# Sixteen groups of graph layers on one core: a second buffer for transposed inputs, constants on another queue, and another order of turns

## The chip, the cores and the metric

The kernel runs on one core of a Trainium2 chip. A core has TensorE (PE, matmuls), VectorE (DVE), ScalarE (ACT), GpSimd (POOL) and SyncE (SP, which here only issues DMAs). Each engine takes its instructions in the order of the program and waits at semaphores. The time is the device time of one execution in microseconds (us).

## The reference, cut to what matters

Two graph layers run over 64 graphs of 128 nodes with 128 features. The first is an attention over edges in hyperbolic space, the second a two-layer perceptron on every pair of connected nodes.

```python
x_t = logmap0(x, C)
left, right = x_t @ att_w[:D], x_t @ att_w[D:]
att = jax.nn.sigmoid(left[:, :, None] + right[:, None, :] + att_b) * adj
x_local = logmap(x[:, :, None, :], x[:, None, :, :], C)
support_t = jnp.einsum('bij,bijd->bid', att, x_local)
L0 = expmap(x, support_t, C)
x = _layernorm(x + L0)

hi = jnp.einsum('bsh,hk->bsk', x, W1[:H])
hj = jnp.einsum('bsh,hk->bsk', x, W1[H:])
h = jax.nn.relu(hi[:, :, None, :] + hj[:, None, :, :] + b1)
y = _layernorm(jnp.einsum('bijk,kl->bijl', h, W2) + b2) * gamma + beta
L1 = jnp.einsum('bij,bijh->bih', adj, y)
x = _layernorm(x + L1)
```

About 3% of the entries of adj are ones, so the second layer is computed for the edges alone.

## The kernel before, in words

The 64 graphs are taken in 16 groups of four (GB = 4), so that a tile is 128 partitions x 512 elements. In the first layer everything is pairwise on such tiles. `logits_raw` (bank<-wlr,xts) multiplies transposed x by the attention weights. `turn_rows`, `spread_rows`, `gram` and `spread_logits` lay row values out over all pairs and form the inner products. ScalarE takes logs and exponentials (esig, lnd, lnn, lse, uw, w, l), VectorE clips and combines, and GpSimd multiplies 128 x 512 tiles (q2e, w, dl, wt) and runs long chains on 128 x 4 tiles (`cols_1`, `cols_2`, `rows_1` to `rows_4`). `with_x_m` and `with_x` apply the weights wt to x.

For the second layer the edges of a graph are numbered: `ranks_in_row` counts them inside a row from the transposed adjacency, `offsets` and `ranks_before` add those of earlier rows (bank<-dgb,trib), and `mask_ranks` on VectorE keeps the numbers in vt_all. `distance` (ACT, absd) and `row_hot` (DVE, si) make a one-hot matrix that says which row an edge belongs to, and `row_ranks` (PE) with `col_hot` (DVE, sj) make the one for its column. Edges come in five tiles per group: tile 0 holds 64 edges of each of the four graphs beyond their first 512, tiles 1 to 4 hold 512 edges of one graph. For each tile, `gather` (PE, bank<-si,tb and bank<-sj,tb) picks hi + hj, `relu` (ACT, ht) follows, `second` (PE, bank<-b2k,onesb and bank<-w2c,ht) applies W2, `keep_y` (ACT, z), `squares` (ACT, sq, with the sums ss) and `inv_std` (ACT, lnv and rstd) take the norm, `turn_hot` (PE) and `row_hot_t` (DVE, sit) scale the turned one-hot matrix by it, `add_rows` (PE, bank<-z,sit) sums over rows, and `gamma_out` (DVE, osb) scales the sum. `turn_x1`, `tables`, `rest1` and `rest2` prepare the tables (tb) that gather reads; the matmul of `tables` is bank<-w1c,x1t. `finish_1` to `finish_3` (POOL, fin), `finish_a`, `finish` and `finish_b` (fbns, ftiny, fo) end a group.

The order of all this is written out by hand. Each engine has a `body` that is called for one turn after the other. In a turn, letters stand for groups: a is the newest, b the one before it, and so on, so a group is worked on in four or five turns at once with three other groups. What one engine has in its `body` is its order, and semaphores (one per step, named in GROUP_STEPS and BATCH_STEPS) tie the engines together. For x there are two copies in DRAM: x_n by rows, kept on chip for all groups in x_all, and x_t transposed, of which only the current group is on chip, in xts. The transposed adjacency is in adjt (read by `ranks_in_row` on PE and by `weights_2` on POOL), the other in adjs. SyncE issues all loads, in the order adjs, xts, x_all, adjt:

```python
            def load_x(g):
                if g > 0:
                    sp.wait_ge(sem["d2"], g)
                    sp.wait_ge(sem["lr"], g)
                    sp.dma_start(xts[:, :], grp(x_t, g)).then_inc(sem["xt_loaded"], 16)
```

where d2 is `gram` of the group before and lr its `logits_raw`.

Of the kernel before, what the change touches and what calls it, by code (L numbers as in the profile page):

```python
# [22 lines left out]
NB = 64  # L23
N = 128
# [28 lines left out]
I32 = mybir.dt.int32  # L53
AX_X = mybir.AxisListType.X
# [3 lines left out]
GROUP_STEPS = """loaded adj_loaded adjt_loaded xt_loaded lr sqx x2 x2m lpn pn pcl at1 at2 xcol lrc rowsb rowst_ps rowst d2 bj_ps  # L58
# [5 lines left out]
ONCE_STEPS = "const_a const_b const selb w2sum w2c b2c ones badr nall okn flag".split()  # L64
# [3 lines left out]
def two_graph_layers(nc, x_n, x_t, adj_n, adj_t, att_w, att_b, W1, b1, W2, b2, gamma, beta,  # L68
                     c_f32, c_fp16, c_sel, out, groups=NG):
    with ExitStack() as ctx:  # L70
# [11 lines left out]
        vt_all = sb("vt_all", [128, NB * N], FP16)  # L82
# [40 lines left out]
        xts = sb("xts", [128, W])  # L123
        adjt = sb("adjt", [128, W])
        adjs = sb("adjs", [128, W])
        adjth = adjt[:, :].bitcast(BF16)
# [35 lines left out]
        self_ = z[0:PARTS * ROWS, 0:2, :].rearrange("k s t -> k (s t)").bitcast(FP16)  # L162
# [18 lines left out]
        g_x1, g_x1t, g_hi, g_hj = xts[:, 0:128], xts[:, 128:256], xts[:, 256:384], xts[:, 384:512]  # L181
        g_h, g_z, g_sq, g_o = qe[:, 0:128], qe[:, 128:256], qe[:, 256:384], qe[:, 384:512]
        g_adj, g_adjt, g_rows, g_out = adjs[:, 0:128], adjt[:, 0:128], sqx[:, 0:128], fo[:, 0:128]
# [90 lines left out]
        def _(sp):  # L274
            sp.dma_start(grp(x_all, 0), grp(x_n, 0)).then_inc(sem["loaded"], 16)
            sp.dma_start(cf[:, :], c_f32).then_inc(sem["const_a"], 16)
            sp.dma_start(wlr[:, :], att_w).then_inc(sem["const_a"], 16)
            sp.dma_start(attb[:, :], att_b.partition_broadcast(128)).then_inc(sem["const_a"], 16)
            sp.dma_start(xts[:, :], grp(x_t, 0)).then_inc(sem["xt_loaded"], 16)
            sp.dma_start(adjt[:, :], grp(adj_t, 0)).then_inc(sem["adjt_loaded"], 16)  # L280
# [3 lines left out]
            sp.dma_start(w1c[:, :], W1).then_inc(sem["const"], 16)  # L284
            sp.dma_start(b1c[:, :], b1).then_inc(sem["const"], 16)
            sp.dma_start(w2[:, :], W2).then_inc(sem["const"], 16)
            sp.dma_start(b2b[:, :], b2.partition_broadcast(128)).then_inc(sem["const"], 16)
            sp.dma_start(gab[:, :], gamma.partition_broadcast(128)).then_inc(sem["const"], 16)
            sp.dma_start(beb[:, :], beta.partition_broadcast(128)).then_inc(sem["const"], 16)
# [8 lines left out]
            def load_x(g):  # L298
                if g > 0:
                    sp.wait_ge(sem["d2"], g)  # L300
                    sp.wait_ge(sem["lr"], g)
                    sp.dma_start(xts[:, :], grp(x_t, g)).then_inc(sem["xt_loaded"], 16)
                    sp.dma_start(grp(x_all, g), grp(x_n, g)).then_inc(sem["loaded"], 16)

            def load_adjt(g):
                if g > 0:
                    sp.wait_ge(sem["w1"], g)
                    sp.wait_ge(sem["rk"], g)
                    sp.dma_start(adjt[:, :], grp(adj_t, g)).then_inc(sem["adjt_loaded"], 16)

            def body(a):
                if a is not None:
                    load_adj(a)
                    load_x(a)
                    load_adjt(a)

            run_groups(sp, body, 0)
# [17 lines left out]
        def _(pool):  # L335
# [11 lines left out]
            def weights_2(g):  # L347
                pool.wait_ge(sem["w0"], g + 1)
                pool.wait_ge(sem["adjt_loaded"], 16 * g + 16)
                tt(w1[:, :], w0[:, :], adjt[:, :], ALU.mult).then_inc(sem["w1"], 1)  # L350
# [146 lines left out]
            def body(a, b, c, d):  # L497
                if b is not None:
                    hold(b)
                    weights_1(b)  # L500
                    weights_2(b)
                    weights_3(b)
                if a is not None:
                    cols_1(a)
                if d is not None:
                    finish_1(d)
# [10 lines left out]
                if b is not None:  # L517
# [4 lines left out]
                    h_part(b)  # L522
                if a is not None:
                    keep_x2(a)
# [5 lines left out]
        def _(act):  # L530
            fn = nc.scalar.activation

            nc.scalar.preload_act_table_set("natural_log_exp_and_others")
            act.wait_ge(sem["ones"], 2)
# [26 lines left out]
            def l0_atanh(g):  # L561
# [3 lines left out]
                if first(g):  # L565
                    bf16_selectors()
# [114 lines left out]
            def distance(g, k):  # L681
                q = TILES * g + k
                if not isinstance(q, int):
                    q = act.to_reg(q)
                act.wait_ge(sem["mid"], g + 1)
# [9 lines left out]
            def relu(g, k):  # L695
                q = TILES * g + k
                act.wait_ge(sem["e_hps"], q + 1)
# [43 lines left out]
            def body(a, b, c, d, e):  # L741
                if b is not None:
                    l0_esig(b)
                    l0_lnd(b)
                if c is not None:
                    distance(c, 1)
                if d is not None:
                    inv_std(d, 1)
                if b is not None:
                    l0_logs(b)  # L750
                if d is not None:
                    squares(d, 2)
                    keep_y(d, 2)
                    relu(d, 3)
# [874 lines left out]
```

## Time and profile before

| | us |
|---|---|
| median of three runs | 574.29 (573.57 to 577.75) |
| the profiled execution | 572.57, of which span 570.8 |
| PE busy in the span | 500.5 (88%) |
| DVE, ACT, POOL busy | 468.2 (82%), 442.6 (78%), 308.8 (54%) |
| granted TensorE clock, mean | 0.977 |
| from the start to the second tables (83.40) | 83.4 |
| twelve turns, tables to tables (83.40 to 471.57) | 388.2 |
| the rest (to 570.8) | 99.2 |

The profiled execution's time is 1.8 us more than its span and 1.7 us below the median. Turns are counted here from one `tables` of PE to the next. In the long middle part every turn holds the same instructions. Busy time is not a bound by itself: matmuls overlap in the record, and a DVE or POOL instruction that is held up after its start counts as busy.

### The profile page before, as it was taken

The numbers are of one execution on the slowest core, as the hardware profiler recorded it, in microseconds if no ns is written. First come the engines' busy times: TensorE is split into PE (matmuls) and PEld (weight loads), VectorE is DVE, ScalarE is ACT, GpSimd is POOL, SyncE is SP. The second block draws the span as 40 slices with busy tenths as digits, with TensorE's granted clock in tenths as the row PEclk, the third lists the DMA queues.
The fourth block names the chain that finished last, engine by engine and source line by source line (L and its number), as shares of the span: only waits on it lengthen the run. The fifth ranks groups of instructions, "written<-read, shape, count | busy, mean of one in ns | idle before, by whom it ended". The sixth has DMA issues, their size and how long they took to land.

```text
span 570.8 us, 13394 instructions
## 1 busy us (share of the span) xinstructions
PE 500.5 (88%) x3556; PEld 362.3 (63%) x3604; DVE 468.2 (82%) x1563; ACT 442.6 (78%) x1525; POOL 308.8 (54%) x884
## 2 busy tenths in 40 slices
PE   2464999999999999999999999999999999998892
PEld 1353677676766767666766667675676766675661
DVE  3657697998899889997997999998988999966624
ACT  3534897978889787977879797977978797988661
POOL 2356456574565646574564657475564657553202
PEclk9999999998999989998999999998998999999998
DMA  6110200112120201112120111212020111000001
GB/s 163 51 60 28 75 20 26 52 38 76 38 75 28 85 20 38 57 38 75 38 76 20 57 38 39 75 38 76 28 86 18 39 56 40 20 19 20 20 20 38
DMA packets 15403, 27.17 MB, mean 48 GB/s; under 512 B 2096, under 2 KB 2864, under 8 KB 15328
## 3 DMA queue, kind: packets, MB, share of 16 engines
q1 hardware_dynamic: 10720, 17.91, 10.3%
q10 hardware_dynamic: 4608, 8.39, 3.9%
q8 instruction: 30, 0.49, 0.4%
q14 instruction: 45, 0.37, 0.2%
HBM read 17.91 MB, written 4.19 MB: 39 GB/s over the span
## 4 chain that ended last, share of the span: by engine, by line
PE 41%; ACT 19%; DVE 15%; issue 12%; DMA 8%; SPq 2%; POOL 1%; POOLq 0%; ACTq 0%; DVEq 0%
PE bank L1492 8%; DMA xts<-x_t 7%; PE bank L1480 6%; PE bank L1413 6%; ACT sq L719 4%; PE bank L1490 3%; PE bank L1464 3%; PE bank L1363 3%; PE bank L1463 3%; PE bank L1306 2%; DVE fbns L1149 2%; PE bank L1478 2%; DVE sj L1114 2%; ACT ht L701 2%; ACT w L624 2%
## 5 line engine op out<-in xcount | busy, mean ns | idle before, releaser
L719 ACT ACTIVATE sq<-bank 128x128 f32<-128x128 f32 x288 | 75.6, 277 | 24.1 <-PE bank L1480 23.3
L1464 PE MATMUL bank<-sj,tb 128*128 128x64 bf16 (+1 forms) x383 | 89.2, 295 | 1.8 <-issue 1.3
L1480 PE MATMUL bank<-w2c,ht 128*128 128x128 f32 x576 | 88.8, 297 | 0.0
L1463 PE MATMUL bank<-si,tb 128*128 128x64 bf16 (+1 forms) x368 | 82.6, 289 | 1.4 <-ACT tb L678 0.6
L1480 PEld LDWEIGHTS bank<-w2c,ht 128*128 128x128 f32 x576 | 73.0, 197 | 16.5 <-issue 14.6
L1492 PE MATMUL bank<-z,sit 128*128 128x128 f32 x512 | 74.1, 288 | 0.0
L1492 PEld LDWEIGHTS bank<-z,sit 128*128 128x128 f32 x512 | 61.9, 191 | 7.7
L692 ACT ACTIVATE absd<-ch,mid_all 128x512 f16<-128x512 f16 x64 | 46.6, 729 | 24.0 <-DVE si L1105 23.9
L1123 DVE TENSOR_TENSOR sit<-bank,rstd 128x512 f32<-128x512 bf16 (+1 forms) x80 | 50.4, 630 | 11.6 <-ACT rstd L729 8.0
L719 ACT ACTIVATION_READ_ACCUMULATOR sq<-bank 128x1 f32 x288 | 59.9, 208 | 0.0
L701 ACT ACTIVATE ht<-bank,b1c 128x512 f32<-128x512 f32 (+1 forms) x80 | 51.7, 646 | 4.6 <-PE bank L1464 4.6
L1114 DVE TENSOR_TENSOR sj<-bank,ch 128x512 bf16<-128x512 f32 (+1 forms) x80 | 50.4, 630 | 5.6 <-PE bank L1437 4.9
L350 POOL TENSOR_TENSOR w<-w,adjt 128x512 f32<-128x512 f32 x16 | 20.7, 1291 | 59.0 <-ACT w L624 59.0
L709 ACT ACTIVATE z<-bank 128x512 f32<-128x512 f32 (+1 forms) x80 | 45.0, 562 | 6.9 <-PE bank L1480 6.9
L1131 DVE TENSOR_TENSOR osb<-bank,gab 128x128 f32<-128x128 f32 x64 | 18.4, 288 | 34.0 <-PE bank L1492 34.0
L484 POOL TENSOR_TENSOR fin<-beb,deg_all 128x512 f32<-128x512 f32 x16 | 16.7, 1044 | 51.3 <-DVE fo L1165 51.3
L1464 PEld LDWEIGHTS bank<-sj,tb 128*128 128x128 bf16 x384 | 31.5, 100 | 19.5 <-issue 2.9
L1463 PEld LDWEIGHTS bank<-si,tb 128*128 128x128 bf16 x384 | 32.3, 101 | 18.0 <-issue 3.3
L1490 PEld LDWEIGHTS bank<-z,sit 64*128 64x128 f32 x128 | 19.2, 188 | 36.7 <-DVE sit L1123 24.0
L345 POOL TENSOR_TENSOR q2e<-lnd,lse 128x512 f32<-128x512 f32 x16 | 20.7, 1292 | 35.8 <-issue 28.0
L1490 PE MATMUL bank<-z,sit 64*128 64x128 f32 x128 | 31.5, 326 | 9.8 <-DVE sit L1123 9.7
L1413 PE MATMUL bank<-w1c,x1t 128*128 128x256 f32 x128 | 33.4, 405 | 5.5 <-ACT x1t L662 5.5
(215 smaller groups left out, 1369.6 us busy)
## 6 DMA issues: line engine op xcount, KB each, us to landing
x_all<-x_n SPq DMA_DIRECT2D x16, 256.0 KB, 3.6
xts<-x_t SPq DMA_DIRECT2D x16, 256.0 KB, 3.1
adjt<-adj_t SPq DMA_DIRECT2D x16, 256.0 KB, 2.7
adjs<-adj_n SPq DMA_DIRECT2D x16, 256.0 KB, 2.8
x_all<-x1s ACTq DMA_DIRECT2D x16, 256.0 KB, 2.3
out<-fo ACTq DMA_DIRECT2D x16, 256.0 KB, 2.0
ch<-c_fp SPq DMA_DIRECT2D x1, 336.0 KB, 6.8
cf<-c_f SPq DMA_DIRECT2D x1, 192.0 KB, 2.7
```

The costliest lines, as they stand in the source:

```text
L692: last = fn(absd[:, :], iota_e[:, 0:T], ACT.Abs, bias=bt(mid_all, GB * g + k - 1, 1), scale=-1.0)
L701: fn(ht[:, 0:w], h_ps[:, 0:w], ACT.Relu, bias=b1c[:, :]).then_inc(sem["e_ht"], 1)
L709: fn(z[:, s, 0:128 * chunks(k)], y_ps[:, 0:128 * chunks(k)], ACT.Copy).then_inc(sem["e_z"], 1)
L719: last = fn(sq[:, cut(n)], y_ps[:, cut(n)], ACT.Square, accum_out=ss[:, s, n:n + 1])
L1114: tt(sj[:, s, 0:w], vg_ps[:, 0:w], rank_tail if k == 0 else rank_main, ALU.is_equal).then_inc(sem["e_sj"], 1)
L1123: tt(sit[:, s, 0:128 * C].rearrange("p (c n) -> p c n", c=C), sit_ps[:, 0:128 * C].rearrange("p (c n) -> p c n", c=C), rstd[:, s, 0:C].uns ...
L1413: last = mm(tab_ps[half][:, 256 * u:256 * u + 256], x1t[:, cut(2 * half + u)], w1c[:, :], start=(u == 0), stop=(u == 1))
L1463: mm(h_ps[:, cols_], tb[:, u, n, 0:128], si[:, s, cols_], start=(n == 0), stop=False)
L1464: last = mm(h_ps[:, cols_], tb[:, u, n, 128:256], sj[:, s, cols_], start=False, stop=(n == PARTS - 1))
L1480: last = mm(y_ps[:, cut(n)], ht[:, cut(n)], w2c[:, :], start=False, stop=(n == C - 1))
L1490: mm(o_ps, sit[half, 0, cut((k - 1) // 2)], z[half, 0, cut((k - 1) // 2)], start=True, stop=False)
L1492: last = mm(o_ps, sit[:, s, cut(n)], z[:, s, cut(n)], start=False, stop=(n == CH - 1))
```

## The change

- xts and adjt get two buffers each; group g uses buffer g % 2, with a semaphore for each buffer. The load of xts for group g now waits for `gram` and `logits_raw` of group g-2, that of adjt for `weights_2` and `ranks_in_row` of g-2. SyncE's order is adjs, adjt, xts, x_all, and it loads x_all as soon as `l0_sqx` of the group before has run.
- Ten loads of constants are issued from ScalarE's queue ahead of its first instruction, not from SyncE's. The selectors c_sel come as bits of bf16 straight into selb; the ScalarE copy selb<-z is gone.
- vt_all keeps four groups in place of sixteen, with a wait that keeps group g off the part of g-4.
- The bodies of PE, ACT and POOL are written in another order. DVE's stays as it is.

```diff
-        xts = sb("xts", [128, W])
-        adjt = sb("adjt", [128, W])
+        xts = [sb("xts0", [128, W]), sb("xts1", [128, W])]
+        adjt = [sb("adjt0", [128, W]), sb("adjt1", [128, W])]
...
-            sp.dma_start(self_, c_sel).then_inc(sem["const_b"], 16)
...
             def load_x(g):
                 if g > 0:
-                    sp.wait_ge(sem["d2"], g)
-                    sp.wait_ge(sem["lr"], g)
-                    sp.dma_start(xts[:, :], grp(x_t, g)).then_inc(sem["xt_loaded"], 16)
+                    sp.wait_ge(sem["sqx"], g)
                     sp.dma_start(grp(x_all, g), grp(x_n, g)).then_inc(sem["loaded"], 16)
+            def load_xt(g):
+                if g == 1:
+                    sp.wait_ge(sem["rowsb"], 1)
+                if g > 1:
+                    sp.wait_ge(sem["d2"], g - 1)
+                    sp.wait_ge(sem["lr"], g - 1)
+                if g > 0:
+                    sp.dma_start(xts[g % 2][:, :], grp(x_t, g)).then_inc(sem[f"xt_loaded{g % 2}"], 16)
...
+            act.dma_start(cf[:, :], c_f32).then_inc(sem["const_a"], 16)
+            act.dma_start(wlr[:, :], att_w).then_inc(sem["const_a"], 16)
...
+            act.dma_start(selb[:, :].bitcast(U16), c_sel).then_inc(sem["const_s"], 16)
...
-            def bf16_selectors():
-                act.wait_ge(sem["const_b"], 16 * 2)
-                act.wait_ge(sem["const"], 16 * 6)
-                fn(selb[:, :], self_, ACT.Copy).then_inc(sem["selb"], 1)
...
+                if g > 3:
+                    dve.wait_ge(sem["e_vg"], TILES * (g - 3))
+                tt(grp(vt_all, g % 4), rank_ps, adjs[:, :], ALU.mult).then_inc(sem["vt"], 1)
...
             def body(a, b, c, d):
-                if b is not None:
+                if c is not None:
+                    h_part(c)
+                if b is not None:
+                    keep_x2(b)
                     hold(b)
                     weights_1(b)
                     weights_2(b)
+                if a is not None:
+                    cols_1(a)
+                if b is not None:
                     weights_3(b)
-                if a is not None:
-                    cols_1(a)
```

In POOL's cycle only the last of these moves anything: `cols_1` of the newest group now stands ahead of `weights_3` (dl). The bodies of PE and ACT are shown by their instructions. Line numbers of the kernel after are up to 17 higher. First PE in the middle of the program, from the end of tile 2's `gather` to `second` of tile 2; before:

```order
L1464 MATMUL bank<-sj,tb 128x512
L1332 MATMUL bank<-selb,rowst 128x512
L1334 MATMUL bank<-rowst,selb 128x128 x4
L1437 MATMUL bank<-si,vt_all 128x512
L1450 MATMUL bank<-identb,si 128x128 x4
L1306 MATMUL bank<-wlr,xts 128x2 x4
L1478 MATMUL bank<-b2k,onesb 128x512
L1480 MATMUL bank<-w2c,ht 128x128 x4
```

and of the change:

```order
L1481 MATMUL bank<-sj,tb 128x512
L1480 MATMUL bank<-si,tb 128x512
L1481 MATMUL bank<-sj,tb 128x512
L1454 MATMUL bank<-si,vt_all 128x512
L1467 MATMUL bank<-identb,si 128x128 x4
L1452 MATMUL bank<-si,vt_all 128x64 x4
L1495 MATMUL bank<-b2k,onesb 128x512
L1497 MATMUL bank<-w2c,ht 128x128 x4
```

`logits_raw` (bank<-wlr,xts) has left this place, `spread_logits` (bank<-selb,rowst and bank<-rowst,selb) is ahead of `gather`, and the first `row_ranks` of the next group (128x64 x4) is in its place. `logits_raw` now stands between `turn_x1` and `tables`, the next stretch of PE, before:

```order
L1478 MATMUL bank<-b2k,onesb 128x512
L1480 MATMUL bank<-w2c,ht 128x128 x4
L1372 MATMUL bank<-cf,x1s 128x128 x4
L1450 MATMUL bank<-identb,si 128x128 x4
L1435 MATMUL bank<-si,vt_all 128x64 x4
L1413 MATMUL bank<-w1c,x1t 128x256 x4
```

and of the change:

```order
L1495 MATMUL bank<-b2k,onesb 128x512
L1497 MATMUL bank<-w2c,ht 128x128 x4
L1389 MATMUL bank<-cf,x1s 128x128 x4
L1467 MATMUL bank<-identb,si 128x128 x4
L1323 MATMUL bank<-wlr,xts 128x2 x4
L1430 MATMUL bank<-w1c,x1t 128x256 x4
```

Between `turn_x1` (bank<-cf,x1s) and `tables` (bank<-w1c,x1t) four small matmuls became four with 128x2 outputs. Next ACT, from a `relu` (ht) that `second` of tile 4 waits for to the copy x1t that `tables` waits for, before:

```order
L701 ACTIVATE ht<-bank,b1c 128x512
L692 ACTIVATE absd<-ch,mid_all 128x512
L624 ACTIVATE w<-qe 128x512
L612 ACTIVATE l<-ucl,one 128x512
L618 ACTIVATE l<-ucl,one 128x512
L662 ACTIVATE x1t<-bank 128x512
```

and of the change:

```order
L713 ACTIVATE ht<-bank,b1c 128x512
L745 ACTIVATE ftiny<-ftiny 128x4
L747 ACTIVATE ftiny<-ftiny 128x4
L702 ACTIVATE absd<-ch,mid_all 128x512
L632 ACTIVATE w<-qe 128x512
L737 ACTIVATE lnv<-ss,eps 128x4
L741 ACTIVATE rstd<-lnv 128x4
L620 ACTIVATE l<-ucl,one 128x512
L721 ACTIVATE z<-bank 128x512
L670 ACTIVATE x1t<-bank 128x512
L626 ACTIVATE l<-ucl,one 128x512
```

The four instructions ftiny, ftiny, lnv and rstd and the copy z came in ahead of x1t, and one of the two logs l went behind it. Earlier in ACT's turn, esig and lnd now stand ahead of the relu of tile 2, not behind it, and the relu of tile 0 ahead of the last distance, not behind it. The other moved place is PE at the very start, for group 0, before:

```order
L1306 MATMUL bank<-wlr,xts 128x2 x4
L1395 MATMUL bank<-inclb,adjt 128x128 x4
L1385 MATMUL bank<-tiny,cf 128x4
L1402 MATMUL bank<-dgb,trib 128x512
L1317 MATMUL bank<-identb,rowsb 128x128
```

and of the change:

```order
L1323 MATMUL bank<-wlr,xts 128x2 x4
L1412 MATMUL bank<-inclb,adjt 128x128 x4
L1402 MATMUL bank<-tiny,cf 128x4
L1334 MATMUL bank<-identb,rowsb 128x128
L1419 MATMUL bank<-dgb,trib 128x512
```

`ranks_before` (bank<-dgb,trib), which `mask_ranks` on DVE waits for, now follows `turn_rows` (bank<-identb,rowsb), which waits for GpSimd's chain; it is so in every group.

## Rows read from the trace of the kernel before

**Rows 1.** Busy time by stretch, each from `tables` to `tables`; then PEclk, DMA share, GB/s.

```profile
243.39:277.35 33.96, 31.33 (x223) 22.80 (x226) 29.48 (x97) 27.38 (x96) 19.20 (x56) 0.95 0.15 48
440.28:471.57 31.29, 29.88 (x222) 21.76 (x226) 29.22 (x97) 27.19 (x96) 19.21 (x56) 1.00 0.15 52
83.40:471.57 388.17, 367.34 (x2664) 265.64 (x2701) 349.33 (x1146) 327.60 (x1141) 230.98 (x661) 0.97 0.15 50
```

**Rows 2.** The same view, one single microsecond.

```profile
265.00:266.00 1.00, 1.00 (x5) 1.00 (x6) 1.00 (x1) 0.00 (x0) 1.00 (x2) 0.50 0.00 0
```

**Rows 3.** Timeline of PE: start, duration, instruction, idle time before and its releaser.

```profile
263.52 1.05 PE L1306 MATMUL bank<-wlr,xts 128*128 128x2 f32 x8 [1.16 <-DMA xts<-x_t]
446.43 0.48 PE L1490 MATMUL bank<-z,sit 64*128 64x128 f32 x2 [0.69 <-DVE sit L1123]
471.57 1.78 PE L1413 MATMUL bank<-w1c,x1t 128*128 128x256 f32 x7 [0.35 <-ACT x1t L662]
```

**Rows 4.** Timeline of DVE, one turn.

```profile
442.18 1.11 DVE L1165 TENSOR_SCALAR fo<-fin,fmv,ftiny 128x128 f32<-128x128 f32 x4
444.57 1.15 DVE L928 TENSOR_SCALAR tiny<-tiny 128x4 f32<-128x4 f32 x1
445.72 0.65 DVE L1123 TENSOR_TENSOR sit<-bank,rstd 128x512 f32<-128x512 bf16 x1
...
471.22 1.16 DVE L919 TENSOR_SCALAR tiny<-tiny 128x4 f32<-128x4 f32 x1
```

**Rows 5.** Timeline of POOL, the same turn.

```profile
443.43 1.04 POOL L484 TENSOR_TENSOR fin<-beb,deg_all 128x512 f32<-128x512 f32 x1 [1.61 <-DVE fo L1165]
444.43 1.27 POOL L363 TENSOR_TENSOR wt<-w,dl 128x512 f32<-128x512 f32 x1
...
471.09 1.27 POOL L355 TENSOR_TENSOR dl<-l 128x512 f32<-128x512 f32 x1
```

**Rows 6.** Timeline of ACT, the same turn.

```profile
456.90 0.60 ACT L709 ACTIVATE z<-bank 128x512 f32<-128x512 f32 x1 [0.45 <-PE bank L1480]
...
465.05 0.32 ACT L725 ACTIVATE lnv<-ss,eps 128x4 f32<-128x4 f32 x1
465.52 0.61 ACT L606 ACTIVATE uw<-ls 128x512 f32<-128x512 f32 x1
...
467.07 0.62 ACT L709 ACTIVATE z<-bank 128x512 f32<-128x512 f32 x1
...
470.24 0.71 ACT L618 ACTIVATE l<-ucl,one 128x512 f32<-128x512 f32 x1
470.92 0.60 ACT L662 ACTIVATE x1t<-bank 128x512 f32<-128x512 f32 x1
```

**Rows 7.** The chain of waits in the first 60 us: start, duration, what.

```profile
13.10 1.91 ACT selb L545
...
18.73 1.13 DVE den L955 x4
...
27.16 2.69 DMA adjt<-adj_t
...
53.57 3.46 PE bank L1413 x8
```

**Rows 8.** Timelines of DVE, then of PE, at the start.

```profile
11.18 0.69 DVE L1093 TENSOR_TENSOR vt_all<-bank,adjs 128x512 f16<-128x512 f32 x1
...
13.11 0.29 DVE L878 TENSOR_REDUCE w2s<-w 128x1 f32<-128x128 f32 x1 [0.64 <-DMA beb<-beta]
15.73 0.74 DVE L899 SCALAR_TENSOR_TENSOR b2k<-b2p,cf,b2k 128x128 bf16<-128x128 bf16 x2
...
14.41 0.29 PE L1317 MATMUL bank<-identb,rowsb 128*128 128x128 bf16 x1 [3.34 <-POOL rowsb L416]
21.70 1.87 PE L1306 MATMUL bank<-wlr,xts 128*128 128x2 f32 x8 [2.05 <-DMA xts<-x_t]
```

**Rows 9.** Timeline of PE near the end.

```profile
539.04 0.28 PE L1478 MATMUL bank<-b2k,onesb 3*128 3x256 bf16 x1 [0.91 <-ACT ht L701]
```

More of the change, by code:

```diff
@@ L684, in distance @@
                     q = act.to_reg(q)
+                if first(g) and k == 0:
+                    act.wait_ge(sem["const_b"], 16)
                 act.wait_ge(sem["mid"], g + 1)
@@ L696, in relu @@
                 q = TILES * g + k
+                if first(g) and k == 0:
+                    act.wait_ge(sem["const"], 16 * 6)
                 act.wait_ge(sem["e_hps"], q + 1)
@@ L793, in body @@
                     l0_atanh(a)
+                if c is not None:
+                    split2(c, 0)
+                    split2(c, 1)
                 if e is not None:
@@ L1305, in logits_raw @@
                 for u in range(GB):
-                    last = mm(lr_ps[:, 2 * u:2 * u + 2], xts[:, cut(u)], wlr[:, :], start=True, stop=True)
+                    last = mm(lr_ps[:, 2 * u:2 * u + 2], xts[g % 2][:, cut(u)], wlr[:, :], start=True, stop=True)
                 last.then_inc(sem["lr"], 1)
@@ L1321, in spread_rows @@
                 if first(g):
-                    pe.wait_ge(sem["selb"], 4)
+                    pe.wait_ge(sem["const_s"], 16)
                 for u in range(GB):
@@ L1345, in gram @@
                 for u in range(GB):
-                    last = mm(d2_ps[:, cut(u)], xts[:, cut(u)], xts[:, cut(u)], start=False, stop=(u == GB - 1))
+                    last = mm(d2_ps[:, cut(u)], xts[g % 2][:, cut(u)], xts[g % 2][:, cut(u)], start=False, stop=(u == GB - 1))
                 last.then_inc(sem["d2"], 1)
@@ L1524, in body @@
                     turn_hot(d, 3)
+                if a is not None:
+                    logits_raw(a)
                 if c is not None:
-                    row_ranks(c, 0)
                     tables(c, 0)
@@ L1549, in body @@
                 if c is not None:
+                    row_ranks(c, 2)
                     gather(c, 0)
@@ L1552, in body @@
                     with_x_m(b)
+                    with_x(b)
                 if c is not None:
-                    row_ranks(c, 2)
-                if b is not None:
-                    with_x(b)
+                    second(c, 0)
                 if a is not None:
                     turn_rows(a)
+                    ranks_before(a)
                 if c is not None:
-                    second(c, 0)
+                    gather(c, 1)
                     row_ranks(c, 3)
-                    gather(c, 1)
+                    turn_hot(c, 0)
+                if a is not None:
+                    spread_rows(a)
+                    gram(a)
+                if c is not None:
+                    second(c, 1)
+                if a is not None:
+                    spread_logits(a)
+                if c is not None:
+                    gather(c, 2)
+                    row_ranks(c, 4)
+                    turn_hot(c, 1)
+                if b is not None:
+                    row_ranks(b, 0)
+                if c is not None:
+                    second(c, 2)
+                    gather(c, 3)
             run_groups(pe, body, 3)
```

174 lines of the change are left out of this document (77 added, 97 removed).

## The prediction, made before the result was known

> **What bounds the kernel now.** I read the busy time by turn first, then the granted clock in single microseconds, then the idle times on PE, and last what DVE, POOL and ACT do at those places. The twelve turns between 83.40 and 471.57 take 388.17 us, so 32.35 each [rows 1]. They are of two kinds. Six take 33.1 to 34.0 us with a mean granted clock of 0.95, the other six 30.6 to 31.5 with 1.00; one of each kind is shown, and 6 x 33.4 + 6 x 31.3 gives the 388.2. In each slow turn there is one stretch of about 3.4 us in which TensorE has its lower level, 1.2 GHz, a granted clock of 0.50 [rows 2]. Each comes within 2.2 us after `logits_raw` began, which had stood idle for its load of xts; the longest of these waits, 1.16 us, is in the longest turn [rows 3]. Two-column matmuls follow the idle time there, so PE does little for two microseconds. In the turn at 440.28 PE didn't wait for xts at all, and it still took 31.29 us, no less than its neighbours of the same kind. So the wait for xts as such costs next to nothing: PE would have waited a little later anyway. What it costs is the lower clock, 2.1 us in half of the turns, 12 us in all.
>
> At the full clock the turn is held by a ring through all engines. PE is busy 29.88 of 31.29 us and waits at two places: 0.69 us for sit of tile 4 and 0.35 us for x1t [rows 3]. DVE is busy 29.22 us, but some of that is being held up. L919 and L928 work on 4 columns per partition and take 1.16 and 1.15 us, and each ends just when a POOL multiply of 1.27 us over 512 columns ends, dl at 472.36 and wt at 445.70 [rows 4, 5]. So two of these are worth about 1 us each per turn, and sit, which PE waits for, stands right behind L928. What starts wt is fin, which waits for fo on DVE: fo ends at 443.29, fin and wt take until 445.70, sit until 446.37. From the end of fo to the end of sit is 3.1 us, and nothing in the change shortens that. ACT is busy 27.19 us, but from the end of `second` of tile 1 (456.90) to x1t (end 471.52) it hardly stops: 14.6 us of ACT's own work lie on the way to `tables` [rows 6].
>
> **The second buffers.** xts is now asked for a turn ahead, so the wait of 0.2 to 1.16 us ahead of `logits_raw` goes entirely, and so do the 2.69 us for adjt in the first turn [rows 7]. adjt in the middle is never waited for. SyncE's order makes x_all of a group wait behind xts of the next one, which waits for the same `gram` as today: no later than now. vt_all's new wait asks for `row_ranks` of four groups back, done two turns ago: nothing. ScalarE no longer copies selb (1.91 us).
>
> **The new order, middle.** I follow one turn with today's durations.
> First the way through ACT. Ahead of x1t come lnv with rstd (465.05 to 465.52, so 0.47), the two ftiny of the same size (0.47), and z (0.48 to the next instruction); l (0.61) goes behind [rows 6]. That makes x1t about 0.8 us later, 0.7 with the small wait that the moved `logits_raw` takes out of this run. The 1.05 us of `logits_raw` [rows 3] now lie where PE would wait for x1t, and PE instead waits about 1 us for ht ahead of `second` of tile 2, since esig and lnd (some 0.5 us each) go ahead of that relu: neither more nor less. From `tables` to `add_rows` of tile 4 PE can save its 0.69 us of waiting and 0.2 us of `ranks_before`, moved on. By this way the turn is 31.3 + 0.7 - 0.9 = 31.1 us, and with x1t's 0.35 us hidden at best 30.9.
> Then the way through POOL. l (L618) ends 1.9 us later than now (0.47 + 0.47 + 0.48 + 0.5), so dl, which needs it, moves from 471.09 to about 472.9 and ends at 474.1 [rows 5, 6]. It no longer holds up L919, which is worth 1.0. But fo begins at 442.18, that is 473.47 in the next turn [rows 4]: dl now runs over fo and over the three tiny instructions ahead of it. If they are held up as L919 is, fo starts at 474.1 to 474.6, 0.6 to 1.1 us later than now; with a `row_ranks` moved ahead of `gather` (0.2 on the way to `with_x_m`) the turn becomes 32.0 us or slightly more. If fo gets in ahead of dl, it is the 30.9 to 31.1 of the other way.
> So a turn at the full clock has the bounds 30.9 and 32.0. I take 31.6: nearer to the upper one, since both overlaps of this kind that I followed are paid in full today.
> The Trainium skill, page "SBUF — State Buffer", section "SBUF: two separate sides", says that VectorE and GpSimd share a port pair as an exclusive lock, taken by DVE instructions in a two-port mode or with two SBUF inputs, and that the loser blocks until the other ends. By this rule the tiny instructions ahead of fo are held up too, and the turn would be the 32.0 us of the upper bound. L919 and L928, which end with a POOL multiply, agree with the rule; no row shows it for those tiny ones.
>
> **The low clock.** PE's idle time is not gone: about 1 us ahead of `second` of tile 2, and up to 1 us ahead of `add_rows` of tile 4. But the two-column matmuls now have dense work on both sides. Nothing today shows such an order, so the bounds are 0 and today's 6 stretches in 12 turns; I take 2, since the idle second of today's longest turn was always followed by one. The middle is then 12 x 31.6 + 2 x 2.1 = 383.4 us in place of 388.2: -4.8. With the bounds it is 370.8 (-17.4) to 384 + 12.6 = 396.6 (+8.4).
>
> **Start.** The copy of selb held back rowst by 0.3 us only, since rowsb was not ready before 14.3 [rows 7, 8]. Something new comes in: `ranks_before` for group 0 stands behind `turn_rows` (14.41), so the mask on DVE runs at 15.1 and not at 11.18, and behind it stand L1082 (0.7) and the centred weights, 3.4 us from 13.11 to 16.47, which then end at 19.8; den waits behind them and starts 1.1 us later than 18.73 [rows 7, 8]. Against that the 2.69 us for adjt go, but POOL's dl and wt go on beside that load today, so PE starts `with_x_m` only some 1.4 us earlier: -0.3 in sum. At 53.57 `tables` of group 0 now has `logits_raw` ahead of it, and here PE's matmuls take nearly twice as long (1.87 against 1.05 us for the same eight) [rows 3, 8], of which 0.6 hide behind x1t: +1.1. Loads over two queues: xts is asked for 1.4 us earlier, but cf, wlr and attb later, behind ScalarE's table load. I take -0.3 for it, and bound the start by -4 and +2.5: +0.5.
>
> **End.** The relu of tile 0 now goes ahead of a distance (0.6 to 0.7 us) for which PE waits 0.91 us at 539.04 [rows 9], and likewise in the turn before; -1.5, between -2 and 0.
>
> **Sum.** -4.8 + 0.5 - 1.5 = -5.8. The profiled execution took 572.57, which becomes 566.8; the median is 1.7 higher, so **568.5 us**.
>
> **Rivals.**
> *The ring closes short* (fo gets in ahead of dl, no low clock): -17.4 in the middle, -1 and -1.5 outside, so 554. For it: both of PE's waits in a full-clock turn are of the sort that an order can hide. Against: dl must meet one of DVE's instructions.
> *Ring and clock trade places* (no gain): 12 x 32.0 + 3 x 2.1 = 390.3, +2.1, and -1.0 outside: 575.4. Each overlap of DVE and POOL that I followed speaks for it, the six low stretches of today against it.
> *Slower, by the low clock*: PE's new idle microsecond ahead of `second` of tile 2 is as long as today's longest wait for xts, and comes in every turn. If PE falls to 1.2 GHz in five of twelve turns or more while dl runs over fo, the middle is 384 + 10.5 = 394.5 or more, +6.3 and up: 580 or 581. It decides from the fourth low stretch on.
> *The change doesn't do what it says*: xts might still be waited for, if the new load of xts hung on SyncE behind adjt, which waits for `weights_2` of the turn before. That one is done at 471.1 of a turn in which gram comes 14 us later, so I give it nothing.
>
> **Chances.** Forecast case 0.42 (564 to 572, half of it faster by over 1%, half within), short ring 0.27 (549 to 562), no gain 0.14 (within 1%), slower 0.17. About 1% (5.7 us) is what can be told from no change here. Faster 0.21 + 0.27 = 0.48; within 1% 0.21 + 0.14 = 0.35, less some that end above: 0.32; slower 0.20. The range goes from the middle of the short ring to the middle of the slower case: 554 to 580.
>
> **What would show it.** After: no DMA ahead of `logits_raw` or `ranks_in_row` past 10 us; turns of 31 to 32 us at clock 1.00; low clock in two or three turns; L919's successor at 0.16 us, and one of ftiny and fo long; PE idle ahead of L1495 in the middle of a turn; den of group 0 near 20. It is wrong if DVE isn't held up by dl in its new place (then 554), or if a low stretch still follows in every second turn.

## The result, and the profile of the changed kernel

The changed kernel takes 569.29 us in the median of four runs (567.82 to 569.53), the kernel before 575.88 in the same comparison. The ratio is 0.9882, with a 95% interval from 0.9834 to 0.993: about 1.2% faster in this comparison. The interval rests on four runs of either kernel; in the experiments below the kernel before came out between 568.45 and 570.98 us in the median of 9 to 19 runs, and the changed kernel was not run again beside it, so how much of the 1.2% would stay is open. Predicted were 568.5 us and a range of 554 to 580. The profiled execution took 569.53 us, of which 567.7 are the span, against a predicted 566.8 for the execution (572.57 before). The total fits better than its parts do:

| us, cut at `tables` | before | after | change | predicted |
|---|---|---|---|---|
| start, up to the second tables | 83.40 | 84.86 | +1.5 | +0.5 |
| twelve turns | 388.17 | 381.38 | -6.8 | -4.8 |
| the rest | 99.23 | 101.46 | +2.2 | -1.5 |
| span | 570.8 | 567.7 | -3.1 | -5.8 |

The busy times by stretch of the changed kernel, columns as in [rows 1] (PE, PEld, DVE, ACT, POOL, each with its count, then PEclk, DMA share, GB/s):

```profile
434.44:466.24 31.80, 29.73 (x223) 21.77 (x226) 29.11 (x97) 27.16 (x96) 19.30 (x56) 1.00 0.13 43
84.86:466.24 381.38, 356.64 (x2667) 261.23 (x2702) 345.89 (x1146) 326.10 (x1141) 231.87 (x661) 1.00 0.15 50
466.24:567.70 101.46, 83.09 (x586) 59.25 (x595) 64.66 (x226) 67.57 (x253) 38.71 (x95) 0.95 0.06 22
```

The two kinds of turn of [rows 1] are gone. All turns take 31.79 to 32.05 us (the first 31.09) at the full clock, and no microsecond of the middle shows the granted clock of 0.50 of [rows 2]. But 31.8 is more than the 31.29 of an undisturbed turn before. So a gain of some 2 us in six turns stands against a loss of about half a microsecond in all twelve. This is where PE waits in such a turn (start, duration, instruction, idle time before it and its releaser):

```profile
434.44 1.99 PE L1430 MATMUL bank<-w1c,x1t 128*128 128x256 f32 x8 [0.17 <-ACT x1t L670]
440.39 0.48 PE L1507 MATMUL bank<-z,sit 64*128 64x128 f32 x2 [0.62 <-DVE sit L1140]
453.83 0.28 PE L1452 MATMUL bank<-si,vt_all 128*128 128x64 bf16 x4 [0.80 <-DVE sj L1131]
454.38 0.38 PE L1495 MATMUL bank<-b2k,onesb 3*128 3x512 bf16 x1 [0.27 <-ACT ht L713]
465.07 1.00 PE L1323 MATMUL bank<-wlr,xts 128*128 128x2 f32 x8
```

`logits_raw` (L1323) waits for nothing now. The two waits of [rows 3] that belong to the ring are still there, 0.62 for 0.69 and 0.17 for 0.35. A new one of 0.80 us comes ahead of `row_ranks` of tile 0, for sj, and the microsecond that I expected for ht is 0.27. DVE and POOL at the seam of two turns, to be held against [rows 4] and [rows 5]:

```profile
433.87 0.17 DVE L934 TENSOR_SCALAR tiny<-tiny 128x4 f32<-128x4 f32 x1
434.59 0.17 DVE L1035 TENSOR_TENSOR ftiny<-ftiny 128x4 f32<-128x4 f32 x1
435.19 2.07 DVE L1182 TENSOR_SCALAR fo<-fin,fmv,ftiny 128x128 f32<-128x128 f32 x4
438.74 0.95 DVE L943 TENSOR_SCALAR tiny<-tiny 128x4 f32<-128x4 f32 x1
```

```profile
435.14 1.27 POOL L359 TENSOR_TENSOR dl<-l 128x512 f32<-128x512 f32 x1 [0.39 <-ACT l L626]
437.39 1.04 POOL L488 TENSOR_TENSOR fin<-beb,deg_all 128x512 f32<-128x512 f32 x1 [0.99 <-DVE fo L1182]
438.39 1.27 POOL L367 TENSOR_TENSOR wt<-w,dl 128x512 f32<-128x512 f32 x1
```

L934, which is L919 of before, takes 0.17 us where it took 1.16, and dl no longer lies over it. dl starts 0.05 us ahead of fo instead, and fo's four instructions take 2.07 us where they took 1.11. L943 (before L928) still ends with wt.

On ScalarE the way from lnd, which den releases, to x1t is one unbroken run (a line with an idle time would say so):

```profile
453.12 0.63 ACT L610 ACTIVATE lnd<-den 128x512 f32<-128x512 f32 x1 [0.32 <-DVE den L973]
...
465.60 0.59 ACT L670 ACTIVATE x1t<-bank 128x512 f32<-128x512 f32 x1
```

It lasts 13.07 us from 453.12 to 466.19. At the start, the chain of waits, against [rows 7], and TensorE's timeline, against [rows 8]:

```profile
1.69 7.10 DMA attb<-att_b
...
20.60 1.13 DVE den L970 x4
```

```profile
8.92 1.84 PE L1323 MATMUL bank<-wlr,xts 128*128 128x2 f32 x8 [8.92 <-DMA attb<-att_b]
```

Near the end, the instruction of [rows 9] waits 0.57 us instead of 0.91:

```profile
535.12 0.28 PE L1495 MATMUL bank<-b2k,onesb 3*128 3x256 bf16 x1 [0.57 <-ACT ht L713]
```

### The profile page after: what moved, and what is told of

Same layout as the page of the kernel before. It is cut to its first block, busy times and chain, and to the rows that moved or that the text cites. A ratio compares the mean times of both kernels' runs of the same rounds, so it can differ in the third digit from the quotient of the medians.

```text
span 567.7 us, 13392 instructions
## 1 busy us (share of the span) xinstructions
PE 490.7 (86%) x3556; PEld 358.6 (63%) x3604; DVE 464.5 (82%) x1563; ACT 439.5 (77%) x1524; POOL 309.1 (54%) x884
## 4 chain that ended last, share of the span: by engine, by line
PE 53%; DVE 19%; ACT 13%; issue 11%; POOL 2%; DMA 1%; ACTq 0%; POOLq 0%; DVEq 0%
PE bank L1509 10%; PE bank L1497 9%; PE bank L1430 6%; PE bank L1481 6%; PE bank L1480 4%; PE bank L1507 4%; ACT ht L713 3%; PE bank L1495 3%; PE bank L1380 3%; ACT sq L731 3%; DVE den L970 3%; DVE sit L1140 2%; PE bank L1372 2%; DVE fbns L1166 2%; DVE sj L1131 2%
## 5 line engine op out<-in xcount | busy, mean ns | idle before, releaser
L1481 PE MATMUL bank<-sj,tb 128*128 128x64 bf16 (+1 forms) x383 | 85.8, 286 | 1.6
L1497 PE MATMUL bank<-w2c,ht 128*128 128x128 f32 x576 | 85.5, 289 | 0.0
L1497 PEld LDWEIGHTS bank<-w2c,ht 128*128 128x128 f32 x576 | 70.3, 191 | 16.6 <-issue 14.7
L1480 PE MATMUL bank<-si,tb 128*128 128x64 bf16 (+1 forms) x353 | 74.6, 278 | 0.1
L1495 PE MATMUL bank<-b2k,onesb 3*128 3x512 bf16 (+1 forms) x80 | 28.9, 361 | 7.0 <-ACT ht L713 6.5
```

Source lines behind the costliest of these rows:

```text
L1480: mm(h_ps[:, cols_], tb[:, u, n, 0:128], si[:, s, cols_], start=(n == 0), stop=False)
L1481: last = mm(h_ps[:, cols_], tb[:, u, n, 128:256], sj[:, s, cols_], start=False, stop=(n == PARTS - 1))
L1495: mm(y_ps[:, 0:128 * C], onesb[:, :], b2w[:, 0:C, :], start=True, stop=False)
L1497: last = mm(y_ps[:, cut(n)], ht[:, cut(n)], w2c[:, :], start=False, stop=(n == C - 1))
```

## The experiments

Twelve kernels, in four batches. The time of before in the four was 568.45, 569.84, 570.98 and 570.81 us, so kernels of different batches are best compared by ratio, or by the cut at `tables` in one trace each. Its single runs in these batches lie between 563.69 and 573.04 us, while no other kernel's spread is over 6.5 us. "Start", "12 turns" and "rest" are those of the profiled execution, and "turn" is the usual one, from `tables` to `tables`.

| kernel | us | ratio (95%) | start | 12 turns | rest | turn | low-clock turns |
|---|---|---|---|---|---|---|---|
| e1 buffers alone | 556.38 | 0.976 (0.9724 to 0.9796) | 81.13 | 373.69 | 99.28 | 31.23 | 0 |
| e2 order alone | 567.66 | 0.9985 (0.9954 to 1.0015) | 83.58 | 381.42 | 100.4 | 31.80 | 0 |
| e3 constants alone | 568.65 | 0.9981 (0.9949 to 1.0012) | 83.70 | 384.56 | 99.14 | 31.24 | 5 |
| e4 old order | 559.12 | 0.9809 (0.9772 to 0.9847) | 82.25 | 373.70 | 99.25 | 31.25 | 0 |
| e5 PE's order | 560.18 | 0.9819 (0.9773 to 0.9864) | 83.54 | 373.87 | 100.29 | 31.23 | 0 |
| e6 ACT's order | 573.01 | 1.0074 (1.0039 to 1.011) | 81.84 | 387.10 | 99.96 | 31.87 | 3 |
| e7 early l | 571.97 | 1.003 (1.0001 to 1.0059) | 84.96 | 384.37 | 100.47 | 31.87 | 1 |
| e8 cf, att_b on SP | 557.81 | 0.9779 (0.9735 to 0.9823) | 82.81 | 372.30 | 99.29 | 31.24 | 0 |
| e9 x1t early | 564.82 | 0.9899 (0.9865 to 0.9933) | 85.84 | 377.86 | 100.2 | 31.52 | 0 |
| e10 ACT's old order | 555.94 | 0.9747 (0.9714 to 0.978) | 85.33 | 368.82 | 99.85 | 30.74 | 0 |
| e11 start | 566.86 | 0.9936 (0.9917 to 0.9955) | 82.76 | 381.40 | 100.44 | 31.80 | 0 |
| e12 together | 554.89 | 0.9725 (0.9699 to 0.9752) | 83.61 | 368.73 | 100.76 | 30.73 | 0 |

### The parts of the change, one at a time

e1 is the kernel before with two buffers for xts and adjt, SyncE's new order and vt_all for four groups (these three were not tried apart):

```diff
-        xts = sb("xts", [128, W])
-        adjt = sb("adjt", [128, W])
+        xts = [sb("xts0", [128, W]), sb("xts1", [128, W])]
+        adjt = [sb("adjt0", [128, W]), sb("adjt1", [128, W])]
```

> The kernel before with the two buffers for xts and adjt, SyncE's new order and the four-group vt_all, and nothing else. Theory A (the low clock needs the idle wait for xts just ahead of the two-column matmuls; at the full clock the old order's turn of 31.3 us is shorter than the new order's 31.8): no low clock in the middle, twelve turns in about 377 us against 388, some 563 us, 6 us faster than the kernel after. Theory B (the two-column matmuls in their old place are enough for the low clock, the wait is not needed): low stretches stay in four or more of the twelve turns, 385 us or more, 571 to 576 us, and the new order is what gains.

By ratio it gains twice as much as the whole change, 2.4% against 1.2%. By time it is 12.9 us below the changed kernel. The clock stays up, and the turn is that of a full-clock turn before:

```profile
329.87:361.10 31.23, 30.01 (x225) 21.74 (x226) 29.24 (x97) 27.09 (x96) 19.22 (x56) 1.00 0.15 52
```

e2 is the kernel before with the three new `body` functions of PE, ACT and POOL, and nothing else.

> The kernel before with the new bodies of PE, ACT and POOL, and single buffers and the constants as before. Both theories: logits_raw comes some 12 us after the gram that frees xts, so one buffer is never waited for; turns of 31.8 us without a low clock, middle 381 us as in the kernel after, about 569 us. If instead the buffers carry the gain of the change (Theory C), xts or adjt is waited for again in every turn and the middle stays near 388 us, 574 us or more.

```profile
401.39:433.19 31.80, 29.91 (x225) 21.78 (x225) 28.71 (x97) 27.28 (x96) 19.37 (x56) 1.00 0.15 51
```

The same 31.80 as in the changed kernel, with one buffer: in the new order the second one isn't needed, and the new order alone gains nothing that can be measured.

e3 is the kernel before with the constants on ScalarE's queue and the selectors without a copy:

```diff
-            sp.dma_start(self_, c_sel).then_inc(sem["const_b"], 16)
+            act.dma_start(selb[:, :].bitcast(U16), c_sel).then_inc(sem["const_s"], 16)
```

> The kernel before with the ten constants on ScalarE's queue and the selectors without a copy. Theory D (attb, third on ScalarE's queue behind the table load, lands at 8.9 us and not at 6.8 us, and the first matmul waits for it): the first logits_raw starts at about 8.9 us instead of 7.46, less 0.3 us for the copy that is gone; the second tables come about 1 us later, middle as before with its low stretches, 574 to 577 us. Rival: two queues bring the start forward by 1 to 4 us, 571 to 573 us.

e4 is the changed kernel with the three old `body` functions, so e1 with e3's edit.

> The kernel after with the old bodies of PE, ACT and POOL, that is e1 and e3 together. Theory A: e1 plus about 1 us for the constants, 564 us, turns of 31.3 us, 5 us faster than the kernel after. Theory B: low stretches in four or more turns, 571 us or more, slower than the kernel after.

Its turns are e1's. So the new order costs the changed kernel 7.7 us in the twelve turns, 2.6 at the start and up to 2.2 in the rest (1.2 if e2's end is taken, see below). Two places where I expected a cost in the new order were open: dl over fo, and PE's own waits.

### Whose order it is

Theory A: ScalarE's new order makes l, and so dl, late, dl lies over fo, and that is the turn of 31.8. Theory B: TensorE's own new order with its wait for sj. e5 is e1 with TensorE's new `body` alone, e6 is e1 with ScalarE's alone.

> The kernel before with two buffers for xts and adjt (556.4 us in the run of the buffers alone), and of the new orders TensorE's alone; VectorE, ScalarE and GpSimd keep the old ones. Theory A (the turn of the new order is 31.8 us and not 31.2 because ScalarE's new order moves l, and with it dl, over fo): the turn stays at 31.2 and the time at 556 to 558. Theory B (TensorE's own new order costs it: row_ranks of tile 0 waits for sj 0.8 us, logits_raw stands directly ahead of tables): the turn is 31.8 and the time 563 to 565.

> The kernel before with two buffers for xts and adjt, and of the new orders ScalarE's alone. Theory A (l late, dl over fo): turn 31.8, time 563 to 565, fo about 2.0 us instead of 1.1. Theory B (TensorE's order): turn 31.2, 556 to 558. If both this kernel and the one with TensorE's order alone keep 31.2, it takes the two together.

Theory B falls: the wait for sj is there in e5 too (0.80 us) and the turn is 31.23. In e6 it is 31.87, so ScalarE's order alone makes the long turn. One of e6's turns with the low clock, then an undisturbed one:

```profile
306.25:339.86 33.61, 31.21 (x222) 22.26 (x225) 29.37 (x97) 27.38 (x96) 19.46 (x55) 0.95 0.14 48
405.19:437.07 31.88, 29.79 (x222) 21.72 (x225) 29.35 (x97) 27.16 (x96) 19.54 (x55) 1.00 0.15 51
```

e7 then takes dl out of the way of fo, in the changed kernel:

```diff
                     l0_w0(b)
+                    l0_at(b)
+                    l0_at2(b)
                 if d is not None:
                     inv_std(d, 3)
-                if b is not None:
-                    l0_at(b)
-                if d is not None:
                     keep_y(d, 4)
                 if c is not None:
                     l0_x1t(c)
-                if b is not None:
-                    l0_at2(b)
```

> The changed kernel with one edit in ScalarE's turn: l of both halves goes ahead of the reciprocal deviation of tile 3, so dl ends about 1.3 us earlier, ahead of fo, and x1t comes about 0.6 us later. Theory A (dl over fo makes the turn 31.8): fo back at 1.1 us, turn 31.1 to 31.4, time 561 to 564. Theory B: fo back at 1.1 us, but the turn stays at 31.8 or becomes longer by x1t's delay, 32.0 to 32.4, time 569 to 575.

fo is short again, dl ends ahead of it, and the turn is 31.87. But dl has not left DVE alone: it now holds up the second of the three tiny instructions ahead of fo, which takes 1.13 us where it took 0.16. DVE, then POOL:

```profile
373.50 1.13 DVE L1033 SCALAR_TENSOR_TENSOR ftiny<-ftiny 128x4 f32<-128x4 f32 x1
374.86 1.11 DVE L1179 TENSOR_SCALAR fo<-fin,fmv,ftiny 128x128 f32<-128x128 f32 x4
```

```profile
373.34 1.27 POOL L359 TENSOR_TENSOR dl<-l 128x512 f32<-128x512 f32 x1
```

So e7 moves the overlap and does not remove it, and cannot refute theory A by itself. What does is e1's fo:

```profile
363.10 1.12 DVE L1181 TENSOR_SCALAR fo<-fin,fmv,ftiny 128x128 f32<-128x128 f32 x4
```

It ends 3.12 us after `tables` began (361.10). In the changed kernel, held up, it ends 2.82 us after `tables` (434.44 to 437.26), and in e7 2.28. So in the long turns fo is done earlier than in e1's short one, and its delay can't be what they have more. I measured two legs in each kernel: from the start of `tables` to the start of lnd, and from there to the end of x1t, behind which the next `tables` begins.

| | tables to lnd | lnd to end of x1t | turn |
|---|---|---|---|
| e1 | 361.10 to 380.36: 19.26 | to 392.28: 11.92 | 31.23 |
| after | 434.44 to 453.12: 18.68 | to 466.19: 13.07 | 31.80 |
| e7 | 373.69 to 391.83: 18.14 | to 405.51: 13.68 | 31.87 |

e7 gained 0.54 us on the first leg, since fo is short, and lost 0.61 on the second, since the second half of l now goes ahead of x1t. That is theory C, a ring: tables, the first tiles, den, lnd, an unbroken run on ScalarE, x1t, tables. In the changed kernel and in e7 the traces show it closed: lnd waits for den (0.32 and 0.31 us), and `tables` begins 0.05 us after x1t ends. In e1 x1t closes it too, but lnd does not wait for den, which ended 0.44 us earlier; it follows ScalarE's own work. The new order puts into that run the relu of tile 2, rstd of tile 3, z of tile 4 and the ftiny, and takes one half of l out: 1.15 us more than in e1.

e9 thins out that run in the changed kernel:

```diff
-                if e is not None:
-                    finish(e)
...
-                if d is not None:
-                    inv_std(d, 3)
...
-                if d is not None:
-                    keep_y(d, 4)
                 if c is not None:
                     l0_x1t(c)
+                if d is not None:
+                    inv_std(d, 3)
                 if b is not None:
                     l0_at2(b)
+                if e is not None:
+                    finish(e)
                 if d is not None:
                     squares(d, 4)
+                    keep_y(d, 4)
...
+                if c is not None:
+                    relu(c, 2)
                 if a is not None:
                     l0_esig(a)
                     l0_lnd(a)
                 if c is not None:
-                    relu(c, 2)
                     inv_std(c, 1)
```

> The changed kernel with ScalarE's instructions between lnd (released by den) and x1t thinned out: the relu of tile 2 goes ahead of esig, and the stores' ftiny, the rstd of tile 3 and the z of tile 4 go behind x1t. Theory C (the turn of 31.8 us is the ring den - lnd - ScalarE's unbroken run of 13.1 us - x1t - tables - den, and the 1.2 us that the new order puts into that run are its cost): PE waits for x1t no more, the turn is 31.2 to 31.3 and the time 560 to 563. Theory A (dl over fo): dl stays where it is within 0.5 us, the turn stays at 31.8, the time at 567 to 570.

The run is down to 11.94 us (388.44 to 400.38), of which 0.60 is x1t's wait for PE; fo is back at 1.12 us, and the turn is 31.52: half of the gain expected. x1t now waits for PE, and what went behind x1t makes the splits late, which TensorE waits for instead:

```profile
373.52 0.39 PE L1435 MATMUL bank<-tb,negb 128*128 128x512 bf16 x1 [0.45 <-ACT tb L676]
388.57 0.28 PE L1451 MATMUL bank<-si,vt_all 128*128 128x64 bf16 x4 [0.80 <-DVE sj L1130]
393.42 0.37 PE L1494 MATMUL bank<-b2k,onesb 3*128 3x512 bf16 x1 [0.36 <-issue]
```

e10 is the changed kernel with ScalarE's old `body`.

> The changed kernel with ScalarE's old order; TensorE's and GpSimd's new orders stay. By theory C the turn is 31.2 to 31.3 (as with TensorE's order alone), the time 560 to 563. If GpSimd's new order has a share in the 31.8, the turn stays above 31.5.

Better than expected: 30.74 us, below every one of the twelve turns of before but the first (30.64). The run from lnd (380.85) to the end of x1t (392.45) is 11.60 us, and TensorE waits once in a turn:

```profile
361.94:392.68 30.74, 29.75 (x225) 21.79 (x227) 27.48 (x96) 27.06 (x96) 19.21 (x56) 1.00 0.16 53
```

```profile
380.98 0.28 PE L1449 MATMUL bank<-si,vt_all 128*128 128x64 bf16 x4 [0.80 <-DVE sj L1128]
```

So GpSimd's new order has no share in the 31.8. Beside TensorE's it even seems to take the turn from 31.23 (e5) to 30.74; e5 and e10 differ in the constants too, which did nothing to the turn in e4. GpSimd's order was not tried alone. ScalarE's run is the same in both, 11.61 us in e5, so the ring of theory C does not explain this half microsecond, and in both `tables` begins 0.2 us after x1t ends, so x1t doesn't close it. What the traces show is the wait for sit, 0.79 us in e5 and gone in e10. In e5 the tiny instruction ahead of sit is held up by wt, as L928 was before. In e10 its like starts 0.12 us ahead of wt and is short. DVE in e5, then DVE and POOL in e10:

```profile
367.98 1.11 DVE L942 TENSOR_SCALAR tiny<-tiny 128x4 f32<-128x4 f32 x1
```

```profile
366.25 0.19 DVE L940 TENSOR_SCALAR tiny<-tiny 128x4 f32<-128x4 f32 x1
366.37 1.27 POOL L367 TENSOR_TENSOR wt<-w,dl 128x512 f32<-128x512 f32 x1
```

### The start

e8 is e4 with cf and att_b back on SyncE's queue.

> Two buffers for xts and adjt, all old orders (556.4 us with the constants as before, 559.1 with all of them on ScalarE's queue), the selectors loaded as they are, without ScalarE's copy; cf and att_b go back to SyncE's queue, the other constants stay on ScalarE's. If the late att_b (landing at 8.8 us) is what the constants cost, the first tables are at 80.5 to 81.2 us and the time is 554.5 to 556.5; if it is something else of the constants, it stays at 558 to 560.

It stays at 557.8, and the start at 82.81, so moving att_b gained nothing there. (The twelve turns are 1.4 us shorter than e4's, since three of them take 30.56 us; why is open.) att_b is on time, but now xts is late, which had been issued 0.47 us earlier than in e1. The chain's row in e1, then in e8:

```profile
2.59 4.05 DMA xts<-x_t
```

```profile
2.12 5.60 DMA xts<-x_t
```

With other constants moving on the second queue at the same time, xts takes 1.55 us longer. Some of this may be scatter: with one queue and the same order of loads it took 4.05 us in e1 and 4.54 in e11 below. By e4 and e8 together the second queue as a whole is the cost, not the place of one load in it. e11 is the changed kernel with all constants on SyncE's queue again, and

```diff
-                    turn_rows(a)
                     ranks_before(a)
+                    turn_rows(a)
```

> The changed kernel with two edits that act on the start alone: all constants are loaded from SyncE's queue again in the order of before (the selectors as they are, without ScalarE's copy), and ranks_before goes back ahead of turn_rows. If the second queue costs 1.1 to 2.2 us (attb landing at 8.8 us, xts slowed by loads beside it) and the order of turn_rows about 1 us, the first tables of group 1 come at 82.0 to 83.0 instead of 84.9, the middle stays at 31.8 a turn, and the time is 566 to 568. If both cost nothing, the start stays at 84.5 or more and the time at 569.

The start is 2.1 us shorter, `logits_raw` starts at 7.18 and den at 18.23:

```profile
2.60 4.54 DMA xts<-x_t
...
18.23 1.14 DVE den L970 x4
```

Of the 2.37 us that den comes earlier, 1.74 are there in `logits_raw`, so they are the loads'; the other 0.63 I put down to the order, which was not tried alone.

### All together

e12 is e10 with e11's edits, and with `row_ranks(b, 0)` behind `gather(c, 3)`, to let its wait for sj run out.

> The changed kernel with four edits: ScalarE's old order (555.9 us, turn 30.74 with one wait of PE left, 0.80 us for sj ahead of row_ranks of tile 0), all constants from SyncE's queue, ranks_before ahead of turn_rows (these two took 2.1 us off the start), and row_ranks of tile 0 behind gather of tile 3. If the wait for sj is PE's own, the turn is 29.9 to 30.1 and the time 543 to 546; if another wait (ht ahead of second of tile 2, x1t ahead of tables) takes its place, the turn is 30.5 to 30.8 and the time 551 to 554.

The second case: the wait for sj is gone, and two for ht have taken its place, 0.61 us in a turn of 30.73. PE's wait for sj was not what held the turn of e10, and what did is not found: den is ready 0.60 us before lnd, and x1t ends 0.22 us before `tables`.

```profile
378.73 0.38 PE L1492 MATMUL bank<-b2k,onesb 3*128 3x512 bf16 x1 [0.34 <-ACT ht L713]
383.38 0.38 PE L1492 MATMUL bank<-b2k,onesb 3*128 3x512 bf16 x1 [0.27 <-ACT ht L713]
```

With a ratio of 0.9725 it is the fastest kernel of the study, though the intervals do not tell it from e10 or e1. It beats the changed kernel (0.9882) by more than both intervals. Against e10 the start is 1.7 us shorter (85.33 to 83.61), and 0.9 are given back in the rest, 0.8 of them in the last stretch, where the clock falls 10.6 us before the end against 8.5 in e10.

## Why the prediction was right, and where it was not

**The second buffers.** Right: the wait ahead of `logits_raw` went entirely, at no cost elsewhere. What it was worth was right too: "what it costs is the lower clock". e1 has no low clock and takes 14.5 us off the twelve turns, against the 12 that I counted in [rows 1].

**The turn at the full clock** was taken as 31.6 and is 31.8, inside the bounds of 30.9 and 32.0. The details were half right. dl did leave L919 and did run over fo. But the three tiny instructions ahead of fo were not held up, since they had ended when dl began (434.99 + 0.16 against 435.14); fo itself was, by 0.96 us. (In e7, where dl runs beside them, one of them is held up, 1.13 us for 0.16.) I put the cost on the way through POOL and took the way through ACT for the shorter one, at 31.1. The run of ScalarE from den to x1t is what carries the cost. I had counted its 0.47, 0.47 and 0.48 for x1t, but not followed them back to den, and not seen the relu of tile 2 ahead of lnd's successors. By legs, against e1, den comes 0.58 us earlier, fo's delay included, and the run is 1.15 us longer: that is the 0.57 us of the turn.

**The low clock** was taken as two stretches and is none, the lower bound. That was the largest error of the sum, 4.2 us, and the turn's 0.2 us, in twelve of them, gave half of it back. What I said of it, idle time at two-column matmuls, holds in e3 in four of its five stretches, with waits of 0.20 to 0.92 us for xts (0.92 in the turn at 370.35). The fifth, at 456, follows a `logits_raw` at 454.42 that waited for nothing. So the idle time makes a fall likelier and is not all of it: in the kernel before, too, five of the six turns without a fall have a wait for xts, of 0.21 to 0.38 us. The runs add that the idle time may also come behind the two-column matmuls, and be short. In the low-clock turn of e6 shown above, `logits_raw` comes first and then a wait of 0.40 us:

```profile
325.05 1.00 PE L1325 MATMUL bank<-wlr,xts 128*128 128x2 f32 x8
326.45 0.39 PE L1497 MATMUL bank<-b2k,onesb 3*128 3x512 bf16 x1 [0.40 <-ACT ht L715]
```

and the granted clock falls at 327. The same wait of 0.40 us stands in all twelve turns of e6, and the clock fell in three. In e7 the wait behind `logits_raw`, ahead of `tables`, is 0.78 or 0.79 us in eleven turns, in which nothing fell, and 1.04 us in the one in which it did. In the changed kernel it is 0.17 us (0.42 in one turn), and no clock falls. The rival "slower by the low clock" named the right mechanism but the wrong wait: the one for ht ahead of L1495 (454.38) is over 10 us ahead of the next `logits_raw` (465.07) there, beside dense work.

**The start** was +0.5 and is +1.5, within its bounds. den came at 20.60, where I had said near 20. The term that failed is "loads over two queues", taken as -0.3: by e1 and e4 it is +1.1. The other two were nearer. I had put the load of adjt at 1.4 us gained, and e1 gains 2.3 (83.40 to 81.13). I had put the new order at 2.2 us lost (1.1 for the later den and 1.1 for `logits_raw` ahead of `tables`), and it is 2.6 between e4 and the changed kernel.

**The end** was -1.5, between -2 and 0, and is +2.2: wrong in sign, and outside its bounds. The relu ahead of a distance did what I said, but 0.34 us of it at the place of [rows 9] and not more. Against it stands the same ring: the turn at 466.24 takes 32.03 us where it took 30.94, and the next 28.59 for 27.92. Another part is the clock. In the last stretch it is 0.86 on average for 0.93 before, and PE is busy 28.04 us for 27.00. e2 and e11, with the same order and a clock of 0.93 and 0.92 there, take 100.4 us for the rest, so the order is 1.2 of the 2.2. Their last stretch is 39.8 us where before took 40.4 and the changed kernel 40.8: there the new order gains 0.6 us, and the two turns ahead of it lose 1.8.

The sum came out near the truth because of errors of both signs: -4.2 for the low clock, +2.2 for the turns, +1 and +3.7 at both ends, 2.7 us in sum. In the median (569.29 for 568.5) even most of that is hidden, since I had added 1.7 us to the profiled execution (566.8) and the measured median lies 0.2 below it (569.53). That the number came so close is luck. The spread of 554 to 580 would have held e10 and e1 as well, that is the rival "the ring closes short". Its condition, though, was stated wrongly: not a fo that dl leaves alone (e7 has that and takes 571.97), but a short run on ScalarE, and for the last half microsecond a sit that wt leaves alone.

The rule of the Trainium skill on the port that VectorE and GpSimd share ("SBUF — State Buffer", section "SBUF: two separate sides") says that, where both need it, the one that comes second blocks until the other's instruction ends. The trace agrees for fo: 1.11 us alone and 2.07 with dl over it. The turn of 32.0 that I had put beside it came close by number. The legs show that the number did not rest on fo.

## What to carry to other kernels

A change in several parts should be timed in parts: here the whole (0.9882) hid one part worth twice as much (0.976) and another, ScalarE's new order, that cost 0.57 us in every turn. When instructions are moved, follow the ring that they are moved into, from its release to its release, and not only the gap that they fill. And of an idle time on TensorE ask what stands beside it: 0.80 us amid dense work left the clock up in every turn here, 0.40 us behind narrow matmuls cost 1.7 us (33.61 against 31.88) in three turns of twelve. And an experiment that should remove an overlap has to be read for where the overlap went: in e7 it only changed the instruction that pays.

## What the runs showed of the hardware

- The granted clock of TensorE fell to 0.50 for about 3.4 us after waits as short as 0.20 us (e3), when the eight two-column matmuls of `logits_raw` were next to them, before or behind. It did so in 3 of 12 turns of e6, all with 0.40 us, and in none of eleven of e7 with 0.78 or 0.79, so the place makes it possible, not certain; once, in e3, it came with no wait that the trace shows. With the waits at 0.17 us (e2, e11) or away from those matmuls (e1, e4, e5, e10) there was none in twelve turns of each.
- Two DMA queues at the start were slower for the load that is waited for: xts took 4.05 us (e1) and 4.54 (e11) with all loads on one queue and 5.60 us (e8) with the loads over two, although it was issued earlier. att_b, of 0.5 KB, took 7.10 us as the third load of ScalarE's queue in the changed kernel.
- GpSimd's multiply of 1.27 us over 512 columns held up the DVE instruction on SBUF tiles that began beside it: a tiny one before (1.16 us in place of 0.17), a run of four in the changed kernel (2.07 in place of 1.11), another tiny one in e7 (1.13 in place of 0.16). Moving it moved the delay. A tiny one that began 0.12 us ahead of it was free (0.19, e10).
